# Attention probabilities turned by a DMA instead of TensorE, with the product with V four slots behind the scores

### Which function is being tuned?

```python
def _L0_attn_ref(x, norm_w, wq, wk, wv, wo, qA, qB, kA, kB, vA, vB, oA, oB):
    h = x * rsqrt(mean(x * x, -1) + EPS) * norm_w
    Q, K, V = (h @ W.T + h @ A.T @ B.T / 16 for W, A, B in ...)   # 16 heads of 128
    Q, K = rope(Q), rope(K)
    valid = (j <= i) & (j >= i - 511)                             # window of 512
    attn = softmax(Q @ K.T / sqrt(128) + where(valid, 0, -inf))
    out = attn @ V
    return residual + out @ wo.T + out @ oA.T @ oB.T / 16

def _L0_ffn_ref(...):       # Hadamard transform, up and gate products, silu, transform, down product
    ...

xn = layernorm(x)           # x: (2, 4096, 2048)
return x + _L0_attn_ref(xn, ...) + _L0_ffn_ref(xn, ...)
```

### What does the change do?

The probabilities of an item are turned by one DMA transpose from SBUF to SBUF (128x640 bf16, 160 KB) that SyncE issues, instead of five TensorE transposes and a copy on ScalarE. The buffers before and behind it become four each: the first four in `tmp`, the second in `xtra` and at the end of `mx`. The product with V comes four slots behind the scores. The 18 weight-sum steps of the attention stage use the place of the low-rank matrix (`loraA_s`) instead of `xtra`, and that matrix is loaded again after them. At the end of the slots, `mix` of the last four items is spread ahead of `out_last` 0, 4, 8 and 12, where it was ahead of `out_last` 0 (item 126) and 4 (item 127).

```diff
--- before.py
+++ after.py
@@ -200,7 +200,8 @@
         d_w = [sem(f"d_w{k}") for k in range(4)]
 
         t_ln, t_bc, t_s1, t_pj, t_x1 = sem("t_ln"), sem("t_bc"), sem("t_s1"), sem("t_pj"), sem("t_x1")
-        t_sc, t_tr, t_av = sem("t_sc"), sem("t_tr"), sem("t_av")
+        t_sc, t_av = sem("t_sc"), sem("t_av")
+        d_tr, d_loraO = [sem(f"d_tr{k}") for k in range(4)], sem("d_loraO")
         t_o1, t_so, t_o2 = sem("t_o1"), sem("t_so"), sem("t_o2")
         t_u, t_g, t_hz, t_q, t_d = sem("t_u"), sem("t_g"), sem("t_hz"), sem("t_q"), sem("t_d")
 
@@ -215,7 +216,7 @@
 
         a_sqrt, a_sq2, a_xn, a_ev = sem("a_sqrt"), sem("a_sq2"), sem("a_xn"), sem("a_ev")
         a_s1, a_x1 = sem("a_s1"), sem("a_x1")
-        a_rot, a_v, a_exp, a_at, a_ao = sem("a_rot"), sem("a_v"), sem("a_exp"), sem("a_at"), sem("a_ao")
+        a_rot, a_v, a_exp, a_ao = sem("a_rot"), sem("a_v"), sem("a_exp"), sem("a_ao")
         a_so, a_su, a_uc, a_sg = sem("a_so"), sem("a_su"), sem("a_uc"), sem("a_sg")
         a_g11, a_g12, a_g21, a_g22, a_zh = sem("a_g11"), sem("a_g12"), sem("a_g21"), sem("a_g22"), sem("a_zh")
         g_zero, g_lora, g_hs, g_acc = sem("g_zero"), sem("g_lora"), sem("g_hs"), sem("g_acc")
@@ -278,8 +279,8 @@
         def loraA(d):
             return loraA_s[:, d * 128:(d + 1) * 128]
 
-        ebuf = [tmp[:, 0:640], tmp[:, 640:1280]]
-        atbuf = [tmp[:, 1280:1920], tmp[:, 1920:2560]]
+        ebuf = [tmp[:, k * 640:(k + 1) * 640] for k in range(4)]
+        atbuf = [xtra[:, k * 640:(k + 1) * 640] for k in range(3)] + [mx[:, 3200:3840]]
         rotb = [tmp[:, 2560:3072], tmp[:, 3072:3584]]
 
         def hs_at(f):
@@ -419,7 +420,7 @@
         T_OF = {}
         for n in range(30):
             T_OF[n] = [NT0 + len(sum(T_OF.values(), [])) + k for k in range(2 if n % 2 == 0 or n == 1 else 1)]
-        T_BUF = [0 if j < NT0 else (j - NT0) % 3 for j in range(64)]
+        T_BUF = [2 if j < NT0 else (j - NT0) % 3 for j in range(64)]
         T_NTH = [sum(T_BUF[i] == T_BUF[j] for i in range(j + 1)) for j in range(64)]
         T_ALL = [sum(b == k for b in T_BUF) for k in range(3)]
 
@@ -654,16 +655,22 @@
                     sy.wait_ge(t_sc, 96)
                 sy.dma_start(out=acc_row(tt), in_=xs_d[512 + tt * 128: 640 + tt * 128, :]).then_inc(d_acc[tt], 16)
 
-            for j in range(16):
-                store_sums(j)
-            load_acc(0)
-            load_acc(1)
-            store_sums(16)
-            load_acc(2)
-            load_acc(3)
-            store_sums(17)
-            for tt in range(4, 8):
-                load_acc(tt)
+            def turn_probs(I):
+                sy.wait_ge(v_nrm, I + 1)
+                if I >= 4:
+                    sy.wait_ge(t_av, I - 3)
+                sy.dma_start_transpose(out=atbuf[I % 4].rearrange("p (k q) -> p k q", q=128),
+                                       in_=ebuf[I % 4]).then_inc(d_tr[I % 4], 16)
+
+            sy.wait_ge(g_lora, 1)
+            sy.wait_ge(t_bc, 12)
+            acc_after = {88: 0, 90: 1, 92: 2, 94: 3, 96: 4, 98: 5, 99: 6, 101: 7}
+            for I in range(128):
+                turn_probs(I)
+                if I - 5 in T_SLOT:
+                    store_sums(T_SLOT.index(I - 5))
+                if I in acc_after:
+                    load_acc(acc_after[I])
             sy.wait_ge(t_av, 128)
             sy.wait_ge(d_x1s, 64)
             sy.dma_start(out=yq, in_=x1scr_d).then_inc(d_x1l, 16)
@@ -758,9 +765,12 @@
                     gp.wait_ge(t_sc, T_SLOT[j] + 1)
                 if j == 0:
                     gp.wait_ge(g_lora, 1)
+                    gp.wait_ge(t_s1, 3)
+                if j == NT0:
+                    gp.wait_ge(t_av, 128)
                 if j == T_BUF.index(1):
                     gp.wait_ge(t_o2, 32)
-                if j == T_BUF.index(2):
+                if j == T_BUF.index(2, NT0):
                     gp.wait_ge(t_so, 2)
                 if T_NTH[j] > 1:
                     gp.wait_ge(d_ts[b], 16 * (T_NTH[j] - 1))
@@ -771,6 +781,12 @@
                 while j < NT0 and T_SLOT[j] < issue_slot(k):
                     load_sums(j)
                     j += 1
+                    if j == NT0:
+                        gp.wait_ge(d_ts[2], 16 * NT0)
+                        gp.memset(loraA_s, 0.0).then_inc(g_zero, 1)
+                        gp.wait_ge(g_zero, 3)
+                        gp.dma_start(out=loraA_s.rearrange("p (d c) -> p d c", c=128)[:, :, 0:64],
+                                     in_=loraA_d.rearrange("p (d c) -> p d c", c=64)).then_inc(d_loraO, 16)
                 if k == 28:
                     for tt in range(8):
                         gp.wait_ge(d_acc[tt], 16)
@@ -894,25 +910,18 @@
                 t.matmul(psc[I % 2][:, 512:640], q_at(hg, hh, qt * 128, 128), k_at(hg, hh, qt * 128 + 512, 128),
                          start=True, stop=True).then_inc(t_sc, 1)
 
-            def turn_probs(I):
-                t.wait_ge(v_nrm, I + 1)
+            def mix(I):
+                hg, qt, hh = item(I)
+                t.wait_ge(d_tr[I % 4], 16 * (I // 4 + 1))
                 if I >= 2:
                     t.wait_ge(a_ao, I - 1)
                 else:
                     t.wait_ge(a_x1, 32)
-                for k in range(5):
-                    mm = t.transpose(ptv[I % 2].bitcast(BF16)[:, k * 128:(k + 1) * 128],
-                                     ebuf[I % 2][:, k * 128:(k + 1) * 128], identb_s)
-                mm.then_inc(t_tr, 1)
-
-            def mix(I):
-                hg, qt, hh = item(I)
-                t.wait_ge(a_at, I + 1)
                 if I % 32 == 0:
                     t.wait_ge(a_v, 12 * (hg + 1))
                 for k in range(5):
                     mm = t.matmul(ptv[I % 2][:, 384:512], v_at(hg, qt + k, hh * 128, 128),
-                                  atbuf[I % 2][:, k * 128:(k + 1) * 128], start=(k == 0), stop=(k == 4))
+                                  atbuf[I % 4][:, k * 128:(k + 1) * 128], start=(k == 0), stop=(k == 4))
                 mm.then_inc(t_av, 1)
 
             for n in range(4):
@@ -961,6 +970,7 @@
 
             def out_rank(half):
                 if half == 0:
+                    t.wait_ge(d_loraO, 16)
                     t.wait_ge(a_exp, 127)
                     t.wait_ge(a_ao, 112)
                 else:
@@ -990,17 +1000,12 @@
                     project(32 + S)
                 else:
                     out_first(S - 96)
-                if S >= 1:
-                    turn_probs(S - 1)
-                if S >= 2:
-                    mix(S - 2)
+                if S >= 4:
+                    mix(S - 4)
             out_rank(0)
-            turn_probs(127)
-            mix(126)
-            for k in range(4):
-                out_last(k)
-            mix(127)
-            for k in range(4, 16):
+            for k in range(16):
+                if k % 4 == 0:
+                    mix(124 + k // 4)
                 out_last(k)
             out_rank(1)
             for k in range(16, 32):
@@ -1296,7 +1301,7 @@
                 v.wait_ge(a_exp, I + 1)
                 v.reciprocal(smax_s[:, p + 2:p + 3], smax_s[:, p + 1:p + 2]).then_inc(v_rc, 1)
                 v.wait_ge(v_rc, I + 1)
-                v.tensor_scalar(ebuf[I % 2], ebuf[I % 2], smax_s[:, p + 2:p + 3], None, op0=ALU.mult).then_inc(v_nrm, 1)
+                v.tensor_scalar(ebuf[I % 4], ebuf[I % 4], smax_s[:, p + 2:p + 3], None, op0=ALU.mult).then_inc(v_nrm, 1)
 
             for n in range(4):
                 stats(n)
@@ -1431,6 +1436,7 @@
                     v.wait_ge(free, 7 * n - 1)
                 elif kind == "u":
                     v.wait_ge(v_sm, 128)
+                    v.wait_ge(t_av, 128)
                 else:
                     v.wait_ge(t_so, 2)
                 v.tensor_add(s1, a21, a22).then_inc(done, 1)
@@ -1694,18 +1700,13 @@
             def exponent(I):
                 p = (I % 2) * 4
                 s.wait_ge(v_sm, I + 1)
-                if I >= 2:
-                    s.wait_ge(t_tr, I - 1)
+                if I >= 4:
+                    s.wait_ge(d_tr[I % 4], 16 * (I // 4))
                 else:
                     s.wait_ge(t_x1, 32)
-                s.activation(ebuf[I % 2], psc[I % 2][:, 0:640], AF.Exp, bias=smax_s[:, p:p + 1], scale=-1.0,
+                    s.wait_ge(t_bc, 12)
+                s.activation(ebuf[I % 4], psc[I % 2][:, 0:640], AF.Exp, bias=smax_s[:, p:p + 1], scale=-1.0,
                              accum_out=smax_s[:, p + 1:p + 2]).then_inc(a_exp, 1)
-
-            def turned(I):
-                s.wait_ge(t_tr, I + 1)
-                if I >= 2:
-                    s.wait_ge(t_av, I - 1)
-                s.copy(atbuf[I % 2], ptv[I % 2].bitcast(BF16)[:, 0:640]).then_inc(a_at, 1)
 
             def mixed(I):
                 hg, qt, hh = item(I)
@@ -1764,19 +1765,15 @@
                 s.activation(s1o[:, k * 512:(k + 1) * 512], psc[k][:, 0:512], AF.Identity, scale=rowmask[3]).then_inc(a_so, 1)
 
```

(14 more changed lines are left out.)

### What did one profiled run look like?

The page is one execution under the profiler, slowest core; times in us unless marked ns, Lnnn a source line. Parts: engine busy times, 40 slices in busy tenths (PEclk is TensorE's granted clock), DMA queues, the critical chain, the costliest instruction groups (busy, mean ns, idle before and its releaser), DMA issues.

```text
span 2037.6 us, 32201 instructions; the slowest of 8 cores (2027.6 to 2037.6 us)
## 1 busy us (share of the span) xinstructions
PE 1946.4 (96%) x10088; PEld 925.5 (45%) x10088; DVE 1291.2 (63%) x2602; ACT 743.6 (36%) x1340; POOL 154.5 (8%) x250
## 2 busy tenths in 40 slices
PE   4888999999998998999999999999999799999999
PEld 2443455555554553444444444444444344444444
DVE  6583774674765655566668766776686598492127
ACT  3663565665664550333333333333333300000000
POOL 2000000000002100000000000000000000110010
PEclk9899999999999999999999999999999999999999
DMA  9342743642536339997779877987775788747946
GB/s 251 80 110 63 154 85 68 120 94 58 117 76 178 87 68 268 186 179 153 145 145 200 177 148 147 212 169 148 147 149 119 184 190 154 222 158 151 243 150 222
DMA packets 76117, 304.43 MB, mean 149 GB/s; under 512 B 7920, under 2 KB 13424, under 8 KB 57520
## 3 DMA queue, kind: packets, MB, share of 16 engines
q0 software_dynamic: 35568, 193.21, 50.3%
q1 hardware_dynamic: 40384, 109.15, 16.0%
HBM read 399.07 MB, written 62.91 MB: 227 GB/s over the span
## 4 chain that ended last, share of the span: by engine, by line
PE 90%; DVE 3%; DMA 3%; issue 2%; ACT 1%; DVEq 0%; SPq 0%; ACTq 0%; POOLq 0%
PE sc L1011 30%; PE pj L877 12%; PE sc L1140 9%; PE tv L1011 8%; PE pj L869 8%; PE pj L1140 4%; PE tv L1140 4%; PE pj L957 4%; PE tv L904 2%; PE tv L914 2%; PE sc L892 1%; PE pj L1085 1%; DMA ao<-xs 1%; DMA war<-wsum 1%; PE pj L980 1%
## 5 line engine op out<-in xcount | busy, mean ns | idle before, releaser
L877 PE MATMUL pj<-hreg,war 128*128 128x512 bf16 x1280 | 291.3, 381 | 6.9 <-ACT tmp L1677 6.9
L877 PEld LDWEIGHTS pj<-hreg,war 128*128 128x128 bf16 x1280 | 122.6, 98 | 151.7 <-issue 10.6
L869 PE MATMUL pj<-war,hreg 128*128 128x512 bf16 x768 | 175.7, 382 | 0.6 <-ACT tmp L1677 0.5
L1011 PE MATMUL sc<-yq,war 128*128 128x512 bf16 x768 | 176.2, 379 | 0.0
L1708 ACT COPY tmp<-tv 128x640 bf16<-128x640 bf16 x128 | 88.7, 693 | 158.4 <-PE tv L904 153.3
L1291 DVE CUSTOM_DVE_ANT_0 sc<-sc,mx 128x640 f32<-128x640 f32 x128 | 106.2, 830 | 56.2 <-PE sc L894 52.8
L1011 PE MATMUL sc<-yq,mx 128*128 128x512 bf16 x512 | 120.9, 379 | 0.0
L1701 ACT ACTIVATE tmp<-sc,smax_s 128x640 bf16<-128x640 f32 x128 | 101.9, 796 | 46.8 <-DVE smax_s L1291 45.3
L1011 PEld LDWEIGHTS sc<-yq,war 128*128 128x128 bf16 x768 | 75.2, 98 | 90.6
L869 PEld LDWEIGHTS pj<-war,hreg 128*128 128x128 bf16 x768 | 73.9, 99 | 88.9 <-issue 4.9
L1792 ACT COPY ao<-sc 128x512 f32<-128x512 f32 x96 | 56.4, 587 | 154.3 <-PE sc L1011 154.3
(11 more groups left out here) (354 smaller groups left out, 3621.9 us busy)
## 6 DMA issues: line engine op xcount, KB each, us to landing
war<-wupT POOLq DMA_DIRECT2D x32, 1024.0 KB, 9.6
war<-wgT POOLq DMA_DIRECT2D x32, 1024.0 KB, 10.4
war<-wsum POOLq DMA_DIRECT2D x32, 1024.0 KB, 6.4
war<-wdB POOLq DMA_DIRECT2D x24, 1024.0 KB, 8.7
xtra<-wdT POOLq DMA_DIRECT2D x34, 512.0 KB, 7.4
wsum<-xtra SPq DMA_DIRECT2D x34, 512.0 KB, 2.9
hreg<-xs SPq DMA_DIRECT2D x9, 1024.0 KB, 8.0
war<-wqT POOLq DMA_DIRECT2D x8, 1024.0 KB, 8.8
```

Of the source, the lines that this page charges most:

```text
L869: t.matmul(bank, h_at(seg, d, (i % 4) * 128, 128), wslot(("v", hg, d // 8))[:, (d % 8) * 512:(d % 8 + 1) * 512], start=(d == 0), stop=False)
L877: t.matmul(bank, wslot(w)[:, d * 256 + (i % 2) * 128: d * 256 + (i % 2) * 128 + 128], h_at(seg, d), start=(d == 0), stop=False)
L1011: mm = t.matmul(bank, left[:, d * 128:(d + 1) * 128], right[:, d * 512:(d + 1) * 512], start=(first and d == 0), stop=(d == 7), skip_group ...
```

### What were the times without the change?

| | us |
|---|---|
| time, median of 3 runs | 2038.11 (2037.3 to 2043.17) |
| the profiled execution: its time | 2039.13 |
| the profiled execution: span of its slowest core | 2037.6 |
| PE busy (matmuls) | 1946.4 (96%) |
| DVE busy | 1291.2 (63%) |
| ACT busy | 743.6 (36%) |
| POOL busy | 154.5 (8%) |
| share of the chain that ended last | PE 90%, DVE 3%, DMA 3%, issue 2% |

### Did it help?

Change in run time: +0.55%.

The changed kernel took 2050.07 us (median of 6 runs) against 2039.81 us of the kernel before: ratio 1.0055, 95% interval 1.0044 to 1.0067. It is slower by about 10 us, where 2010 us had been predicted. One of the six executions took 2132.02 us, with the cores of one die at a lower clock than the others; the ratio leaves it out.

The account below looks back on a forecast made before the run. TensorE was taken to bound the attention slots: 2038 us less 36 for the removed matmuls plus 7 for the late reload of yq gave 2009 us. Predicted 2010 us, range 1998 to 2130.

Parts of the forecast that it names:

- The gain of TensorE: In the 128 attention slots: five turning matmuls of 0.28 us leave each slot, 36 us of TensorE on the path.
- the DMA stays hidden: In the attention slots: a 160 KB DMA per slot on SyncE's queue, some 13 us of lead, costs nothing.
- The end of the attention: Behind the slots: last product with V 9 us later, so yq's reload is some 7 us late and TensorE waits.
- The rival in the prediction: Attention slots: a turning DMA outlasts a slot, its queue sets the pace; at 5 us each about 2127 us; slower 0.34.

### Why was the prediction wrong?

**The main cause.** (A slot of the attention computes the scores of one item and one unit of projection; a turn is the DMA that turns one item's probabilities.) The change is slower because the product with V waits for turning DMAs that land late whenever large loads run. With these DMAs left out and all else of the change kept (the product with V read a constant matrix), the kernel took 2016.04 us instead of 2050.07, and 2040.04 before the change: the turning DMAs cost 34 us, and with the 12 us of the other moves (below) that is more than the 36 us of the removed matmuls. Of the 34 us, 21.8 are TensorE's direct waits for them on the slowest core of the profiled execution; the rest is longer waits elsewhere and matmuls at a lower clock. The forecast was 2010 us.

**The gain of TensorE: right.** The prediction took five turning matmuls, 0.28 us, out of each of 128 slots, 36 us in all. The slot went from 4.50 to 4.22 us. TensorE does bound the steady slot.

**The step that failed: the DMA stays hidden.** The prediction priced the turning DMA by the nearest row, a plain store of 512 KB on the same queue that landed in 2.8 us, gave it about 13 us of lead, and concluded that it is hidden and that the loads of weights beside it have room.
The row that should have warned was in the profile before: the share of DMA time. GpSimd's queue moves its loads in bursts of 1 MB and more, and what matters to a small transfer is not the mean share but how long a burst lasts, mostly 9 to 15 us and 25 to 28 us for the first, against the lead. Median landing (4.4 us) and mean throughput (one turn per 4.22 us) are both fine in the changed kernel, and it is still slower: from the issue of a turn to its use there were 15.2 us for the first item, about 16 in the slots after it and about 11 in the last 32, and what lies over it stalls TensorE, which waits for little else and can't make it up. On the slowest core turn 0 was issued at 220.2 us, PE wanted it at 235.4 and had it at 248.9:

```profile
248.94 0.69 PE L923 MATMUL tv<-xtra,xq 128*128 128x128 bf16 x5 [13.59 <-DMA xtra<-tmp]
```

**That the number of packets matters, and the queue does not.** With plain copies of the same bytes, 9 packets per engine instead of 42, the kernel took 2029.56 us, 20 us less, and the stall at slot 4, where TensorE needs a turned item for the first time, fell from between 12.0 and 15.2 us to between 2.9 and 4.6 us. The other 14 of the 34 us stay with plain copies. No run made plain copies of 256-byte packets, so that it is the number of packets and not the turning as such is argued: from the equal counts, and from the turns' packets being short themselves, 4.8% of the engines' time for 354 of them. With SyncE's two 1 MB stores ahead of the first turn given to ScalarE's queue, that turn still landed in 27.5 to 29.9 us and the time was the same, 2050.28 us; with them issued later instead, after the eighth turn, it landed in 14.0 to 14.6 us on half the cores and 16.6 to 22.0 on the others. So their traffic counts, and not whose queue they are in. The Trainium skill, "DMA: Bandwidth & Descriptors", section "Issuing engines are not separate DMA queues", says that DMAs of all issuing engines run on the same 16 and interleave, and the trace agrees. A queue that holds nothing but turns was not run; with the stores and the loads of the residual rows both moved to ScalarE's queue, and only the weight-sum stores left beside the turns, the kernel took 2055.65 us.

**The clock adds to each stall.** After the wait of 13.59 us above, five matmuls of 128 columns took 0.69 us instead of 0.44: the granted clock was at the lower of its levels, 1.2 GHz instead of 2.4. TensorE stood still from 235.4 to 248.9 us, and the granted clock was 0.50 from 239.1 to 252.8. By stretch (the last columns are clock, DMA share and GB/s), the changed kernel's core 6, 222 to 360 and 645 to 775 us:

```profile
222.00:360.00 138.00, 123.50 (x673) 60.94 (x685) 80.84 (x198) 61.33 (x135) 4.78 (x9) 0.95 0.75 129
...
645.00:775.00 130.00, 107.41 (x598) 53.00 (x609) 67.23 (x158) 33.44 (x96) 24.62 (x20) 0.92 0.72 132
```

In the kernel before the same stretches had 1.00 and 0.97:

```profile
222.00:360.00 138.00, 138.00 (x890) 72.75 (x888) 84.95 (x207) 82.60 (x173) 5.82 (x11) 1.00 0.48 97
...
645.00:775.00 130.00, 124.17 (x845) 67.28 (x842) 77.72 (x167) 59.03 (x135) 22.34 (x19) 0.97 0.47 98
```

Part of the low time lies in the stall itself and costs nothing; slot 5, right behind the stall at slot 4, was 0.8 to 2.5 us too long, which bounds what it costs there. Over the whole kernel, PE was busy 1920.4 us with the turning DMAs and 1912.4 without them, for the same matmuls (medians of the six cores with complete records): the lower clock is at most some 8 of the 34 us.

**The end of the attention: right in kind, too large.** The prediction put 7 us on the last product with V moving eight units later, since the reload of `yq` hangs on it. The reload was issued at 790.88 us on core 6 and landed 18.6 us later, VectorE waited 4.25 us for it and TensorE 5.97 us behind VectorE:

```profile
809.54 2.36 DVE L1411 TENSOR_TENSOR xq<-yq 128x2048 bf16<-128x2048 bf16 x2 [4.25 <-DMA yq<-x1scr]
...
812.64 1.87 PE L990 MATMUL pj<-war,xq 128*128 128x512 bf16 x4 [5.97 <-DVE hreg L1417]
```

The stretch from slot 127 to the up product grew by 4 us (53.1 to 57.1). Without turning DMAs it still grew by 3.6, so they are not its cause; that it is the later place of the last product with V fits these waits, but no run put it back alone.

**What the prediction did not look at: the side moves.** These are the later places of two transfers at the end of the attention. GpSimd now waits for the last weight-sum store, clears and reloads the low-rank matrix before it scales the residual rows, and the loads of those rows stand in SyncE's program between the turns. Without turning DMAs slots 96 to 127 took 111.9 us, where 113.7 less 31 x 0.28 us is 105.0: 7 us, which were in no term. With the loads of the residual rows issued earlier, the rows scaled ahead of that wait, and the turns kept, the kernel took 2045.81 us, 4 us less than changed. The sum then reads: 36 us gained, 12 given back by the end and the side moves (2040.04 - 36 = 2004 against 2016), 34 by the turning DMAs; -36 + 12 + 34 = +10. It comes out by construction, as the 12 and the 34 are differences of measured times; the stretches above give 11 for the 12 (3.6 and 7).

**The rival in the prediction: right side, wrong mechanism.** It said that the kernel turns slower if one turning DMA takes longer than a slot, its queue then setting the pace, at 5 us each about 2127 us. (It set 640 us against 551 us of slots; on the slowest core the slots ran from 215.3 us and not from 222, so 558.) The median turn did take longer than a slot, 4.4 against 4.22 us, but several were under way at once and the queue never set the pace: 4.22 us slots ran on undisturbed for tens of slots. It was the latency in bursts. The range reached up to this case, so the measured 2050 us lies inside it by a path that the prediction did not have.

### What carries over to other kernels?

As this case shows it, a transfer on the path is priced by its number of packets and by the longest burst of large packets that can run beside it, not by its bytes, its latency alone or the mean share of the DMA engines. Compare that worst landing with the lead, in time and at the shortest slots. An engine that is 100% busy gives back nothing: a lead that is enough in 120 of 128 slots can lose more in the other eight than the change saves in all; and what moves beside the main change (the order in a queue's program, a reload) belongs in the sum.

### What did the runs show of the hardware?

- A turning DMA of 128x640 bf16 from SBUF to SBUF: 672 packets, 2.6 us to landing alone, 1.2 us to issue on SyncE; with others pending the issue took up to 11.9 us on the slowest core. A plain copy of the same size: 2.0 us, 0.5 us to issue.
- While two queues both have work they get the same number of packets, whatever the size: 357 to 354 and 356 to 352 in two windows of 14 us, 189 to 184 in one of 7 us (748 to 755 us, changed kernel, core 6).
- A turn beside a burst of loads mostly lands when the loads are through: of 150 turns on the eight cores that took over 10 us, 139 landed with no packet of GpSimd's queue in the next microsecond; of 115 such plain copies, 48.
- With the stores of x moved behind the eighth turn, some cores ran much slower than their neighbours (2050 to 2066 us on the cores with odd numbers against 2029 to 2044 us in the profiled execution, other cores in the other three), and on core 5 packets of 8 KB took 1.7 us in the mean instead of 0.6 for some 28 us. What sets this off is not known.
